# A two-layer graph network on one core: the edge stage in the order of the sort by source

**Profile.** The page is one execution under the profiler, slowest core; times in us unless marked ns, Lnnn a source line. Parts: engine busy times, 40 slices in busy tenths (PEclk is TensorE's granted clock), DMA queues, the critical chain, the costliest instruction groups (busy, mean ns, idle before and its releaser), DMA issues.

```text
span 1989.3 us, 34845 instructions
## 1 busy us (share of the span) xinstructions
PE 1318.6 (66%) x7776; PEld 1007.8 (51%) x7776; DVE 1465.0 (74%) x4865; ACT 1087.0 (55%) x2973; POOL 1124.5 (57%) x1056
## 2 busy tenths in 40 slices
PE   7777457787777777665555134333443399999998
PEld 3565345555555555444343134333333277777776
DVE  8788679999999999565555455555555378888887
ACT  0677438888888777533333211111111089999998
POOL 2355565555555654377777677777777533333332
PEclk9888779999999999855555566666666699999999
DMA  4577434444444444111111133333333456656653
GB/s 127 233 289 295 161 100 148 138 138 132 152 143 134 136 134 134 49 45 44 45 44 45 47 63 59 54 61 61 59 58 56 93 166 201 204 192 204 202 197 124
DMA packets 137304, 246.89 MB, mean 124 GB/s; under 512 B 36203, under 2 KB 50284, under 8 KB 134319
## 3 DMA queue, kind: packets, MB, share of 16 engines
q1 hardware_dynamic: 97262, 195.39, 28.8%
q0 software_dynamic: 40000, 51.04, 12.5%
HBM read 118.15 MB, written 123.17 MB: 121 GB/s over the span
## 4 chain that ended last, share of the span: by engine, by line
PE 27%; DVE 21%; issue 21%; POOL 20%; DMA 7%; ACT 3%; POOLq 1%; DVEq 0%; ACTq 0%; SPq 0%
PE pb L1604 9%; PE pb L1597 9%; POOL xs_room L838 6%; POOL agg_tab L852 5%; POOL x_tab L795 4%; DMA meta_tab<-row_stage,move_idx 4%; DVE a_stat L958 3%; DVE ar L951 2%; POOL g L785 2%; PE pb L1578 2%; PE pb L1590 2%; DVE ar L953 2%; DVE msg L1053 2%; DVE hid_room L1063 2%; PE pb L1384 2%
## 5 line engine op out<-in xcount | busy, mean ns | idle before, releaser
L1578 PE MATMUL pb<-hot,same 128*128 128x128 f32 x800 | 153.6, 380 | 283.7 <-DVE hot L1311 252.4
L738 POOL DMA_INDIRECT xin<-in_x_dram,slots_a x200 | 212.1, 1061 | 209.2 <-issue 181.4
L1578 PEld LDWEIGHTS pb<-hot,same 128*128 128x128 f32 x800 | 149.1, 292 | 287.9 <-issue 287.9
L838 POOL DMA_INDIRECT xs_room<-x_tab,slots_d x200 | 197.2, 986 | 63.0 <-issue 60.0
L1604 PE MATMUL pb<-w2m,hid_room 128*128 128x128 f32 x1568 | 191.2, 275 | 0.8 <-DVE ar L1347 0.8
L1597 PE MATMUL pb<-agg,w1m 128*128 128x512 f32 x392 | 186.3, 598 | 1.5 <-ACT agg L1884 1.5
L1872 ACT COPY xs_room<-pb 128x512 f32<-128x512 f32 x25 | 14.6, 585 | 310.6 <-PE pb L1578 310.6
L1604 PEld LDWEIGHTS pb<-w2m,hid_room 128*128 128x128 f32 x1568 | 182.9, 192 | 1.5 <-DVE ar L1347 1.0
L852 POOL DMA_INDIRECT agg_tab<-xs_room,e_rows x100 | 157.7, 1577 | 39.0 <-issue 29.9
L711 POOL DMA_INDIRECT meta_tab<-row_stage,move_idx x100 | 97.9, 979 | 124.1 <-DVE move_idx L1000 59.1
L1660 ACT ACTIVATE ar<-ar,a_bias,a_rstd 128x128 f32<-128x128 f32 x392 | 161.9, 491 | 0.0
(11 more groups left out here) (241 smaller groups left out, 3701.5 us busy)
## 6 DMA issues: line engine op xcount, KB each, us to landing
g_tab<-same SPq DMA_DIRECT2D x23, 1105.0 KB
agg_tab<-same SPq DMA_DIRECT2D x29, 872.0 KB
ax<-in_x_dram SPq DMA_DIRECT2D x98, 256.0 KB, 3.1
x_tab<-ar SPq DMA_DIRECT2D x98, 256.0 KB, 2.2
ar<-agg_tab SPq DMA_DIRECT2D x98, 256.0 KB, 2.9
out_dram<-xin SPq DMA_DIRECT2D x98, 256.0 KB, 2.4
ax<-x_tab SPq DMA_DIRECT2D x50, 256.0 KB, 2.7
ae<-x_tab SPq DMA_DIRECT2D x48, 256.0 KB, 2.7
```

The costliest lines, as they stand in the source:

```text
L738: gp.indirect_dma_start(out=rows[:, k, j], out_offset=None, in_=x, in_offset=bass.IndirectOffsetOnAxis(ap=slots_a[:, k, j, c:c + 1], axis= ...
L838: gp.indirect_dma_start(out=rows[:, k, j], out_offset=None, in_=x1_tab, in_offset=bass.IndirectOffsetOnAxis(ap=slots_d[:, k, j, c:c + 1], ...
L1578: last = te.matmul(pb[k][0:P, j * D:(j + 1) * D], same4[:, k, i, j * P:(j + 1) * P], msg2[:, 0, i, 0:D], start=(i == 0), stop=(i == U - 1))
```

**Timings so far.**

| | us |
|---|---|
| time, median of 3 (range) | 1992.54 (1991.11 to 1995.9) |
| profiled execution, its own time | 1991.41 |
| its span in the trace | 1989.3 |

**Computes.**

```python
# attention, eight heads (layer1 in the kernel), then one (layer2 in the kernel)
h = x @ W;  s_src = h @ a[:f];  s_dst = h @ a[f:]
edge_e = exp(-leaky_relu(s_src[src] + s_dst[dst], 0.2))
h_prime = segment_sum(edge_e[:, None] * h[dst], src) / (segment_sum(edge_e, src)[:, None] + 1e-16)
...
x = layernorm(x + elu(where(deg == 0, x, h)))
# edges
x_src = x[src];  x_dst = x[dst]
sim = sum(x_src * x_dst) / (norm(x_src) * norm(x_dst))
msg = relu(x_src + edge_attr) * ((sim + 1) * 0.5 >= 0.5)
agg = segment_sum(msg, dst)
# network, on all N nodes
x = layernorm(x + relu(((1 + eps) * x + agg) @ W1 + b1) @ W2 + b2)
```

**Change tried.** The edge stage goes in the order of the sort by source. The sort moves the edge's own number along with the pair. In layer 1, beside the rows of `x`, GpSimd gathers the edge's features by that number, and they are stored to a table in the order of the sort, from which the edge stage loads them. In layer 2, ScalarE also keeps each finished row on chip, multiplied by one or by zero. In the edge stage, the sources' rows are the kept rows plus a product on TensorE (`fix`), which fills in, from the rows of one gather of last sources (`bnd`), those whose source goes on in the next tile. Only the targets' rows are gathered each turn. The buffers of the edge stage move, as the room of the kept rows is no longer free.

```diff
 # GpSimd, layer 1: get_x, then the order around it
+    pool.wait_ge(g2_zeroed, 16 * G2_PARTS)
+    pool.wait_ge(agg_zeroed, 16 * AGG_PARTS)
     def get_x(turn, k, first):
         ...
         for j in range(U):
             for c, rows in enumerate((xs, xd)):
                 gp.indirect_dma_start(out=rows[:, k, j], ..., in_=x, ...).then_inc(rows_in[k], 16)
+        for j in range(U):
+            gp.indirect_dma_start(out=ef[:, k, j], ..., in_=edge_attr, ...slots_a[:, k, j, 2:3]...).then_inc(rows_in[k], 16)
 # SyncE, layer 1
     def keep(turn, k, use):
-        sp.wait_ge(rows_in[k], use * (32 * U) + 32 * U)
+        sp.wait_ge(rows_in[k], use * (48 * U) + 48 * U)
         sp.dma_start(xs_all[...], xs[:, k]...).then_inc(xs_kept, 16)
+        sp.dma_start(ef_tab[ds(turn, 1)]..., ef[:, k]...).then_inc(xs_kept, 16)
 # ScalarE, layer 2: norm2
     last.then_inc(x1_ready, 1)
+    act.wait_ge(x1_ready, turn + 1)
+    for j in range(U):
+        a.activation(xs_all[:, ds(turn * (U * D) + j * D, D)], x1s[:, w, j], ACT.Identity, scale=keep_all[:, ds(turn * U + j, 1)])
 # GpSimd, edges
+    gp.indirect_dma_start(out=bnd, ..., in_=x1_tab, ...bnd_idx[:, 0:1]...).then_inc(bnd_in, 16)
     def get_ends(turn, k):
-        for c, (rows, landed) in enumerate(((ra, rows_in), (rb, b_in))):
-            for j in range(U):
-                gp.indirect_dma_start(out=rows[:, k, j], ..., in_=x1_tab, ...slots_d[:, k, j, c:c + 1]...).then_inc(landed[k], 16)
+        for j in range(U):
+            gp.indirect_dma_start(out=rb[:, k, j], ..., in_=x1_tab, ...slots_d[:, k, j:j + 1]...).then_inc(rows_in[k], 16)
 # ScalarE, edges: once a turn, two turns ahead
+    def boundary(turn, k):
+        if not isinstance(turn, int) or turn >= 2:
+            act.wait_ge(fix_psum, turn - 1)
+        for j in range(U):
+            last = a.activation(bndx[:, k, j], bnd, ACT.Identity, scale=ident[0:T, ds(turn * U + j, 1)])
+        last.then_inc(fix_ready, 1)
 # TensorE, edges
+    def fix(turn, k):
+        pe.wait_ge(fix_ready, turn + 1)
+        if not isinstance(turn, int) or turn > 0:
+            pe.wait_ge(xsrc_ready, turn)
+        te.matmul(pb[5][0:P, :], tail_t, bndx[:, k].rearrange(flat), start=True, stop=True).then_inc(fix_psum, 1)
     def edges(turn, k, use):
         if not isinstance(turn, int) or turn < TURNS - 1:
             ekey_row(turn + 1)
+            fix(turn + 1, 1 - k)
 # VectorE, edges
+    def sources(turn, k):
+        dve.wait_ge(fix_psum, turn + 1)
+        v.tensor_tensor(ra[:, k].rearrange(flat), pb[5][0:P, :], xs_all[:, ds(turn * (U * D), U * D)], ALU.add).then_inc(xsrc_ready, 1)
     def edges(turn, k, use):
         ...
         edge_sums(turn)
         if more:
+            sources(turn + 1, 1 - k)
             equal_keys(turn + 1, 1 - k, isinstance(turn, int) and turn == 0)
 # SyncE, edges: load_ea
-    ...  sp.dma_start(ea[:, k]..., edge_attr rows of the turn).then_inc(e_in[k], 16)
+    sp.dma_start(ea[:, k]..., ef_tab[ds(turn, 1)]...).then_inc(e_in[k], 16)
```

More of the change, by code:

```diff
@@ L65, in build_gnn @@
         x1s = sb("x1s", [P, 2, U, D])
-        rooms = {"late": [xs_all[:], 0, T * D],
-                 "tables": [xin[:].rearrange("p w u d -> p (w u d)"), 0, 4 * U * D],
+        rooms = {"tables": [xin[:].rearrange("p w u d -> p (w u d)"), 0, 4 * U * D],
                  "runs": [hid_room[:].rearrange("p w c e -> p (w c e)"), 0, 4 * G],
@@ L78, in carve @@
             return flat.rearrange(f"p ({' '.join(names)}) -> p {' '.join(names)}", **dict(zip(names, shape))) if len(shape) > 1 else flat
-        def late(rows, *shape):
-            return carve("late", rows, *shape)
         ident = sb("ident", [128, 128])
@@ L107, in build_gnn @@
         x1_tab = dram("x1_tab", (N, D))
-        meta_tab = dram("meta_tab", (P * TS, 2), I32)
+        meta_tab = dram("meta_tab", (P * TS, 3), I32)
+        ef_tab = dram("ef_tab", (TURNS, P, U * D))
         g2_zeroed = sem("g2_zeroed")
@@ L118, in build_gnn @@
         key16 = sb("key16", [P, 2, T], BF16)
-        pair_i = sb("pair_i", [P, T, 2], I32)
+        pair_i = sb("pair_i", [P, T, 3], I32)
         hot = sb("hot", [P, 2, U, HI + LO], BF16)
@@ L136, in build_gnn @@
         move_idx = sb("move_idx", [P, 2, U], I32)
-        row_stage = sb("row_stage", [P, 2, U, 2], I32)
+        row_stage = sb("row_stage", [P, 2, U, 3], I32)
         keys_padded = sem("keys_padded")
@@ L166, in build_gnn @@
         moved = [sem(f"moved_{j}") for j in range(U)]
-        meta_in = sb("meta_in", [P, T, 2], I32)
-        meta_i = sb("meta_i", [P, T, 2], I32)
+        meta_in = sb("meta_in", [P, T, 3], I32)
+        meta_i = sb("meta_i", [P, T, 3], I32)
         key_pad = sb("key_pad", [P, T + 2])
@@ L214, in build_gnn @@
         a_norm = sem("a_norm")
-        slots_a = sb("slots_a", [P, 2, U, 2], I32)
+        slots_a = sb("slots_a", [P, 2, U, 3], I32)
         slots_c = sb("slots_c", [P, 2, U], I32)
@@ L282, in build_gnn @@
         turns_of = ((TURNS + 1) // 2, TURNS // 2)
-        rows_before = (None, [32 * U * n for n in turns_of], [48 * U * n for n in turns_of])
+        rows_before = (None, [48 * U * n for n in turns_of], [64 * U * n for n in turns_of])
         put_before = [[stage * 16 * U * n for n in turns_of] for stage in range(4)]
@@ L308, in build_gnn @@
         s2_ready = sem("s2_ready")
-        bslots_ready = sem("bslots_ready")
         sc2_a = sem("sc2_a")
@@ L318, in build_gnn @@
         x1_free = sem("x1_free")
-        ekey_i = sb("ekey_i", [P, 2, T], I32)
         ekey = sb("ekey", [P, T])
         ekey16 = sb("ekey16", [P, 2, T], BF16)
-        eslot_i = sb("eslot_i", [P, T, 2], I32)
         trash = sb("trash", [P, U])
@@ L329, in build_gnn @@
         zero = same4_room[:].rearrange("p w u e -> p (w u e)")
-        slots_d = sb("slots_d", [P, 2, U, 2], I32)
+        slots_d = sb("slots_d", [P, 2, U], I32)
         e_count = sb("e_count", [P, U])
@@ L335, in build_gnn @@
         simt = sb("simt", [P, 4, U])
[L336 to L342, removed]
+        ra = x1s
+        rb = xin[:, 0:2]
+        ea = xin[:, 2:4]
+        ef = same4_room[:, 0, 0:2].rearrange("p k (u d) -> p k u d", u=U)
+        sqr = hid_room[:].rearrange("p w c e -> p (w c e)")[:, 0:3 * U * D].rearrange("p (c u d) -> p c u d", c=3, u=U)
+        junk_room = ar[:, 1].rearrange("p i u d -> p (i u d)")
+        junk_at = [sum(U - i for i in range(j)) * P for j in range(U)]
+        e_junk = [junk_room[:, junk_at[j]:junk_at[j] + (U - j) * P] for j in range(U)]
+        e_sum = xt[:].rearrange("p c (u d) -> p c u d", u=U)
+        keep_all = next_key
+        tail_t = shift[0:T, :]
+        bnd_flat = agg[:].rearrange("p u f -> p (u f)")
+        bndx = bnd_flat[0:T, 0:2 * U * D].rearrange("p (w u d) -> p w u d", w=2, u=U)
+        bnd = bnd_flat[0:T, 2 * U * D:2 * U * D + D]
+        bnd_idx = sb("bnd_idx", [T, 1], I32)
+        tail_psum = sem("tail_psum")
+        bnd_in = sem("bnd_in")
+        fix_ready = sem("fix_ready")
+        fix_psum = sem("fix_psum")
+        xsrc_ready = sem("xsrc_ready")
         ekey_step = sem("ekey_step")
         ekeys_ready = sem("ekeys_ready")
-        dslots_ready = sem("dslots_ready")
-        b_in = [sem(f"b_in_{k}") for k in range(2)]
         e_in = [sem(f"e_in_{k}") for k in range(2)]
@@ L366, in build_gnn @@
         post_sum = ar[:, 1]
-        agg_flat = agg[:].rearrange("p u f -> p (u f)")
+        agg_flat = bnd_flat
         hin = agg_flat[:, 0:2 * G].rearrange("p (w u d) -> p w u d", w=2, u=U)
@@ L484, in _ @@
             sp.dma_start(eps1[:], epsm.partition_broadcast(128)).then_inc(weights_loaded, 16)
[L485 to L489, removed]
             g2_flat = g2_tab.rearrange("n f -> (n f)").rearrange("(p f) -> p f", p=P)
@@ L518, in keep @@
             def keep(turn, k, use):
-                sp.wait_ge(rows_in[k], use * (32 * U) + 32 * U)
+                sp.wait_ge(rows_in[k], use * (48 * U) + 48 * U)
                 sp.dma_start(xs_all[:, ds(turn * (U * D), U * D)], xs[:, k].rearrange(flat)).then_inc(xs_kept, 16)
+                sp.dma_start(ef_tab[ds(turn, 1)].rearrange("o p f -> (o p) f"), ef[:, k].rearrange(flat)).then_inc(xs_kept, 16)
             def next_a(group, i):
@@ L538, in kept @@
             def kept(turn):
-                sp.wait_ge(xs_kept, turn * 16 + 16)
+                sp.wait_ge(xs_kept, turn * 32 + 32)
                 sp.sem_inc(xs_free, 1)
@@ L586, in load_ea @@
                     sp.wait_ge(emsg_ready, turn - 1)
[L587 to L592, removed]
+                sp.dma_start(ea[:, k].rearrange(flat), ef_tab[ds(turn, 1)].rearrange("o p f -> (o p) f")).then_inc(e_in[k], 16)
                 if not isinstance(turn, int) or turn >= 2:
@@ L649, in _ @@
             gp = nc.gpsimd
-            gp.memset(key_i[:], N)
-            gp.memset(ekey_i[:], N).then_inc(keys_padded, 1)
+            gp.memset(key_i[:], N).then_inc(keys_padded, 1)
             gp.memset(ones[:], 1.0)
@@ L682, in _ @@
```

(80 more changed lines are left out.)

**Effect.** The kernel now needs 3.8% more time.

The changed kernel takes 2071.14 us (median of 4 runs, 2070.39 to 2073.51); the kernel before takes 1994.18 us (4 runs, 1991.11 to 1995.9). The ratio is 1.0384, with a 95% interval of 1.0365 to 1.0404: slower by 77 us. The profiled execution took 2070.39 us, its span is 2068.4 us.

What follows compares the result with a forecast made beforehand. Layer 1 was taken to be bound by a ring of puts, landing, ScalarE and gathers, the edge turn by a 15 us chain. The sum 1992.5 + 104 + 2 - 60 gave about 2039 us, range 1995 to 2085.

Steps and rivals of the forecast that it cites:

- The ring in layer 1: Layer 1: puts, landing, ScalarE, gathers form a ring, so GpSimd's 6.3 us wait a turn is not free slack.
- The ring's size: Layer 1: four gathers add 5.5 us, ScalarE gives back about 1 us; +99 us over 22 turns, +5 us for first gathers.
- Layer 2: Layer 2: stays GpSimd's, the four extra copies fit ScalarE's idle time; +2 us.
- The edge stage: Edges: turn falls from GpSimd's 17.8 us to another ring's 15 us; -65 us over 25 turns, +5 us ahead, so -60.
- The way to the other side: Layer 1: the 6.3 us wait absorbs the four gathers, only the edge gain stays, about 1937 us; faster by over 0.3% 0.14.

**Why the prediction was right, and 32 us too low.**

It said 2039 us, with a range of 1995 to 2085 us, and the kernel takes 2071.14 us, against 1994.18 us before. The main cause is the one it named: the four gathers of edge features that each turn of layer 1 gained, and the ring that they lengthened. Layer 1 went from 585.2 to 674.7 us. With these gathers left out it took 595.5 us, and the kernel 1985.59 us.

That the total is off by no more than 32 us is in part luck, as two errors partly cancel: the edge stage saved 43 us less than forecast, and layer 1 cost 14.5 us less.

**The ring in layer 1: right.** The claim was that GpSimd's wait of 6.3 us a turn is not slack, because it ends a ring: GpSimd's puts (the scatters of a turn's finished rows into a table) land, which frees a projection buffer for ScalarE, whose next copy of transposed rows (`xt`) stands behind its copy into that buffer, and GpSimd's gathers wait for that `xt` copy; then puts again. After the change ScalarE waits up to 5.7 us for that release (22.7 us in 200, against 0.7 before), the turn is 26.26 us against 22.41, and VectorE, which was busy 96 us in 100, is busy 78 to 84. Issuing the puts ahead of the gathers, with all DMAs kept, took the puts out of the ring: the turn came down to 22.9 us and the kernel to 2002.41 us. TensorE's lower clock does not explain the longer turns: one in a stretch with a mean granted clock of 0.80 took 25.73 us, one in a stretch with 0.98 took 26.09 us. VectorE's wait for ScalarE comes back turn after turn, seven times from 400 to 600 us, 21.1 us in all. The Trainium skill, "Perfetto Trace Analysis", section "Optimization Strategy", reads consistent bubbles on an engine that should be saturated as a possible lack of buffers. Here ScalarE's wait behind it was indeed for one of two buffers, but the order of GpSimd's instructions was enough to end that wait.

**The ring's size: a little too large.** The term was 5.5 us for four gathers less 1 us that ScalarE gives back, over 22 turns, +99 us, and +5 us for the first ones. The gathers took 5.0 us (1.25 us each with their gap, not 1.38), ScalarE gave back the 1 us (3.59 us from its copy into the buffer to the next gather, 4.58 before), and layer 1 grew by 89.5 us, of which 73.2 us in the 19 middle turns, 13.6 ahead of them and 2.7 behind.

**Layer 2: right.** The extra copies on ScalarE were to fit its idle time, +2 us; it was +2.5 us.

**The edge stage: the step that failed.** The sum for a turn after the change held TensorE's sums of messages, its product of the next turn's keys (key rows), the `fix` product, VectorE's add that forms the sources' rows, and its work from the comparison of keys to the messages: 15 us, so 60 us were to be saved. (The terms add up to 14.9 us, which is 2.9 us under the 17.8 us of a turn before, where the forecast counted 2.6; that is some 7 us in 25 turns.) The turn took 17.1 us, where over 20 turns it had been 17.6 us on the mean, and the stage saved 16.9 us. What the sum left out is program order on ScalarE. ScalarE copies the sums of a turn before it makes the squares of the next; VectorE's reduction waits for the squares, and the add of sources stands behind the reduction. So behind TensorE's sums came a copy, two squares and a reduction of 1.75 us, longer than key rows and fix product. The same order stood in the kernel before, where GpSimd's eight gathers and four adds took 17.8 us a turn; that they hid it there is an inference, which no run tested. With that copy moved behind the squares, and no work added or left out, the turn was 14.8 us on the mean, the stage 390.5 us in place of 446.5, and the kernel 2010.42 us: the 15 us were those of a kernel whose ScalarE had another order.

**Left out altogether:** the stretch ahead of the first gather of layer 1, where the sort now moves three numbers an edge, +3.7 us. It is not clear of the spread between runs: with the new sort other kernels reached that gather at 255.2 to 256.6 us, the changed kernel at 257.9; with the old sort it came at 254.2 and 255.4.

**The way to the other side** that was named, that GpSimd's wait in layer 1 absorbs the new gathers, did not happen: of 6.34 us, 5.15 stayed.

Not settled: 10.3 us by which layer 1 is longer than before even without the gathers; and, with the puts ahead, some 15 us by which it is longer than without the gathers. The same order of puts and gathers made layer 1 of the kernel before 16.5 us longer, so it has a price of its own. The two changes of order, puts ahead and the later copy of the sums, gave back 69 and 61 us one by one. No run has both; if they add up, the kernel would take about 1942 us, an estimate, and the change would be a gain.

**What to carry to other kernels.**

An engine's idle time is room for new work only if what ends the wait doesn't depend on that engine's own earlier work; follow the releaser one full turn back before you count on it. Where work is moved from one stage into another, its price is set by the ring that it joins there, and its cheapest cure may be the order of two blocks of instructions. When the engine that set the pace of a stage gets lighter, sum up the next chain with the program order of each engine in it, not with the data it needs alone: a copy that stands ahead of an unrelated square is a link.

**What the runs showed of the hardware that was not expected.**

In the kernel before, the longest turns of layer 1 go with a lower granted clock of TensorE. The columns are the stretch and its length, then PE, PEld, DVE, ACT and POOL busy, the granted clock, the DMA share and GB/s:

```profile
377.00:399.00 22.00, 17.06 (x105) 12.15 (x104) 21.20 (x68) 17.77 (x55) 12.32 (x13) 1.00 0.47 142
...
711.00:735.00 24.00, 19.10 (x109) 14.09 (x109) 21.60 (x71) 18.52 (x57) 12.88 (x12) 0.93 0.43 131
```

At 1.00, the upper level of 2.4 GHz, the turn is 22.3 us; the one from 711.75 to 735.31 us takes 23.56 us at a mean of 0.93, so for a part of it the clock was at the lower level of 1.2 GHz. With the puts ahead of the gathers in the kernel before, ten of 19 turns took 23.2 to 23.8 us, all at a mean of 0.93, the nine at 1.00 took 22.3 to 23.0 us, and the kernel took 2010.08 us in place of 1993.6. A mean below 1.00 does not always go with a long turn: in the kernel before, one at 0.92 took 22.52 us, and in the changed kernel with puts ahead of gathers six at 0.92 took 22.1 to 22.7 us. That the clock makes the long turns longer, and not the longer turns the lower clock, no run here shows.
